# Blocks turned in squares of 32 by VectorE and put in order through HBM, in place of TensorE transposes, from the second pass's ninth block on

## What was changed

From block 24 on, a block is no longer transposed by TensorE. VectorE turns each 32x32 square of the gathered block into `turned`; four DMAs of the sync queue write it to a scratch tensor in HBM with the squares put in their transposed places, in runs of 32 numbers (128 bytes), and one DMA reads it back into `xt`, in runs of 128 numbers per tile, two tiles side by side. There are four buffers in SBUF and four in HBM. A block's read is issued behind the next block's writes. The turns stand ahead of tiles on VectorE, at places laid out beforehand. At the start, the second, third and fourth fold come later in the order (the last two behind the first tiles), and TensorE does 16 matmuls of the identity ahead of the first fold and 20 ahead of block 3's transpose.

```diff
+TURNED = BLOCKS + 8
 SINGLES = 8
-EVENTS = [("w", 0), ("x", (0,)), ("w", 1), ("x", (1,)), ("x", (2,)), ("w", 2), ("x", (3,)), ("x", (4,)), ("w", 3)]
-EVENTS += [("x", (b,)) for b in range(5, SINGLES)] + [("x", (b, b + 1)) for b in range(SINGLES, NB, 2)]
+EVENTS = [("w", 0), ("x", (0,)), ("w", 1), ("x", (1,)), ("x", (2,)), ("x", (3,)), ("x", (4,)), ("w", 2), ("x", (5,)),
+          ("w", 3), ("x", (6,)), ("x", (7,))]
+EVENTS += [("x", (b, b + 1)) for b in range(SINGLES, TURNED, 2)]
...
+YSLOTS = 4
...
     for i in range(NM):
-        while e < len(EVENTS) and e <= EVENT_OF[needs(i)]:
+        ahead = needs(min(i + 6, NM - 1))
+        while turn < NB and (turn <= ahead or (lands[turn] + 1 <= now and len(turns.get(i, ())) < 1)):
+            turns.setdefault(i, []).append(turn)
+            now = max(now, lands[turn])
+            turn += 1
+        while e < len(EVENTS) and e <= EVENT_OF.get(needs(i), -1):
...
-WARM_UPS = 0
+WARM_UPS = {0: 16, 5: 20}
...
+        turned = sb("turned", [P, YSLOTS, 2, P])
...
-            for p in range(NPASS):
+            def move_out(b):
+                k = tiles_in(b)
+                sp.wait_ge(turned_ready, TURN_OF[b] + 1)
+                if b - YSLOTS >= TURNED:
+                    sp.wait_ge(moved[b % YSLOTS], slot_count(b - YSLOTS, 16))
+                for q in range(4):
+                    sp.dma_start(squares[b % YSLOTS, :, :, 0:k, q, :].rearrange("k r t c -> r t k c"),
+                                 turned[32 * q:32 * q + 32, b % YSLOTS, 0:k, :].rearrange("r t (k c) -> r t k c", k=4),
+                                 ).then_inc(out_moved[b % YSLOTS], 16)
+
+            def move_in(b):
+                p, n = b // BLOCKS, b % BLOCKS
+                if XT_AFTER[p] is not None and n == 0:
+                    sp.wait_ge(prod_ready, last_macro(XT_AFTER[p]) + 1)
+                sp.wait_ge(out_moved[b % YSLOTS], slot_count(b, 64))
+                sp.dma_start(xt[:, n, XT_AT[p]:XT_AT[p] + PASS_ROWS[p]],
+                             squares[b % YSLOTS, :, :, 0:tiles_in(b), :, :].rearrange("k r t q c -> (k r) (t q c)"),
+                             ).then_inc(moved[b % YSLOTS], 16)
...
+            for b in range(TURNED, NB):
+                move_out(b)
+                if b > TURNED:
+                    move_in(b - 1)
+                if (b - 1) % BLOCKS == BLOCKS - 1:
+                    load_dense((b - 1) // BLOCKS - 1)
+            move_in(NB - 1)
+            for p in range(NPASS - 2, NPASS):
+                load_dense(p)
...
-                if b >= GSLOTS:
+                if GSLOTS <= b < GSLOTS + TURNED:
                     pool.wait_ge(tp_filled, EVENT_OF[b - GSLOTS] + 1)
+                elif b >= GSLOTS + TURNED:
+                    pool.wait_ge(turned_ready, TURN_OF[b - GSLOTS] + 1)
...
+                for _ in range(WARM_UPS.get(e, 0)):
+                    pe.matmul(acc[:, 0:P], ident[:], ident[:], start=True, stop=True)
...
-                if seen["x"] < needs(i):
-                    seen["x"] = needs(i)
-                    pe.wait_ge(tp_stored, EVENT_OF[needs(i)] + 1)
+                while seen["x"] < needs(i):
+                    seen["x"] += 1
+                    b = seen["x"]
+                    if b >= TURNED:
+                        pe.wait_ge(moved[b % YSLOTS], slot_count(b, 16))
+                    elif b == min(needs(i), TURNED - 1):
+                        pe.wait_ge(tp_stored, EVENT_OF[b] + 1)
...
+            def turn(b):
+                dve.wait_ge(block_in[b % GSLOTS], landed(b))
+                if b - YSLOTS >= TURNED:
+                    dve.wait_ge(out_moved[b % YSLOTS], slot_count(b - YSLOTS, 64))
+                k = tiles_in(b)
+                nc.vector.transpose(turned[:, b % YSLOTS, 0:k, :].rearrange("p t n -> p (t n)"),
+                                    gathered[b % GSLOTS][:, 0:k, :].rearrange("p t n -> p (t n)"),
+                                    ).then_inc(turned_ready, 1)
+
             for i in range(NM):
+                for b in TURNS_BEFORE.get(i, ()):
+                    turn(b)
...
+    squares = nc.dram_tensor("squares_dram", (YSLOTS, 4, 32, 2, 4, 32), F32, kind="Internal").ap()
```

More of the change, by code:

```diff
@@ L141, in last_macro, with slot_count @@
     return max(i for i in range(NM) if MACROS[i][0] == p)
+YSLOTS = 4
+def slot_count(b, each):
+    return each * sum(1 for i in range(TURNED, b + 1) if i % YSLOTS == b % YSLOTS)
 def event_places():
@@ L155, in due @@
         return lands[EVENTS[e][1][-1]] if EVENTS[e][0] == "x" else 0
-    def free(e, i):
-        p = None if EVENTS[e][0] != "x" else XT_AFTER[EVENTS[e][1][0] // BLOCKS]
-        return p is None or last_macro(p) < i
+    turns, turn = {}, TURNED
     for i in range(NM):
-        while e < len(EVENTS) and e <= EVENT_OF[needs(i)]:
+        ahead = needs(min(i + 6, NM - 1))
[4 more added lines that the diff above has]
+        while e < len(EVENTS) and e <= EVENT_OF.get(needs(i), -1):
             before.setdefault(i, []).append(e)
@@ L167, in event_places @@
         if i in SUMS_BEHIND:
-            if e < len(EVENTS) and due(e) <= now and free(e, i):
+            if e < len(EVENTS) and due(e) <= now:
                 pre.setdefault(i, []).append(e)
@@ L176, in event_places @@
                 e += 1
[L177 to L183, removed]
+    assert e == len(EVENTS) and turn == NB
+    return before, pre, post, turns
+EVENTS_BEFORE, EVENTS_PRE, EVENTS_POST, TURNS_BEFORE = event_places()
+PLACE = {EVENTS[e][1][-1]: i for i, es in EVENTS_BEFORE.items() for e in es if EVENTS[e][0] == "x"}
+PLACE |= {EVENTS[e][1][-1]: i + 1 for at in (EVENTS_PRE, EVENTS_POST) for i, es in at.items() for e in es}
+PLACE |= {b: i + 5 for i, bs in TURNS_BEFORE.items() for b in bs}
+TURN_OF = {b: n for n, b in enumerate(range(TURNED, NB))}
 MIX_USES = []
@@ L193 @@
 for n, (p, w, first, _) in enumerate(MIX_USES):
-    at = max(first - 6, PLACE[EVENT_OF[p * BLOCKS + 4 * w + 3]], MIX_USES[n - 2][3] + 1 if n > 1 else 0)
+    at = max(first - (6 if p else 1), PLACE[p * BLOCKS + 4 * w + 3], MIX_USES[n - 2][3] + 1 if n > 1 else 0)
     assert at <= first
@@ L202, with build @@
 K_HELD = {c: c - 2 for c in range(2, 2 + GSLOTS)}
-WARM_UPS = 0
+WARM_UPS = {0: 16, 5: 20}
 FOLD_BIAS_AT = 40
 TOWER_LOADS = 3
-def build(nc, dense_t, ids, tables, w_pair, b_pair, w1, w1t, b1, w2, b2, w3, kres_in, ident_in, sel_in, out):
+def build(nc, dense_t, ids, tables, w_pair, b_pair, w1, w1t, b1, w2, b2, w3, kres_in, ident_in, sel_in, squares, out):
     ctx = ExitStack()
@@ L260, in build @@
         block_in = [sem(f"block_in{i}") for i in range(GSLOTS)]
+        turned_ready = sem("turned_ready")
+        out_moved = [sem(f"out_moved{i}") for i in range(YSLOTS)]
+        moved = [sem(f"moved{i}") for i in range(YSLOTS)]
         tp_filled = sem("tp_filled")
@@ L304, in _, with load_dense @@
                 sp.dma_start(free_rows(w_eff, g), w1[row:row + FREE_ROWS, :]).then_inc(w_eff_in, 16)
-            for p in range(NPASS):
+            def move_out(b):
[15 more added lines that the diff above has]
+                             ).then_inc(moved[b % YSLOTS], 16)
+            def load_dense(p):
                 sp.wait_ge(pij_ready, QUARTERS * (p + 1))
@@ L392, in _ @@
             pe.wait_ge(ident_loaded, 16)
-            for _ in range(WARM_UPS):
-                pe.matmul(acc[:, 0:P], ident[:], ident[:], start=True, stop=True)
             for i in range(NM):
@@ L506, in store @@
                     p, n, k = what[0] // BLOCKS, what[0] % BLOCKS, len(what)
-                    if XT_AFTER[p] is not None:
-                        act.wait_ge(prod_ready, last_macro(XT_AFTER[p]) + 1)
                     last = copy(xt[:, n:n + k, XT_AT[p]:XT_AT[p] + PASS_ROWS[p]],
@@ L518, in mix @@
                     act.wait_ge(prod_ready, MIX_USES[n - 2][3] + 1)
-                act.wait_ge(tp_stored, EVENT_OF[p * BLOCKS + 4 * w + 3] + 1)
+                for b in range(p * BLOCKS + 4 * w, p * BLOCKS + 4 * w + 4):
+                    if b >= TURNED:
+                        act.wait_ge(moved[b % YSLOTS], slot_count(b, 16))
+                if b < TURNED:
+                    act.wait_ge(tp_stored, EVENT_OF[b] + 1)
                 rows = slice(XT_AT[p], XT_AT[p] + PASS_ROWS[p])
@@ L615 @@
     out = nc.dram_tensor("y_dram", (1, BATCH), F32, kind="ExternalOutput").ap()
+    squares = nc.dram_tensor("squares_dram", (YSLOTS, 4, 32, 2, 4, 32), F32, kind="Internal").ap()
     build(nc, d["dense_t"], d["ids"], [d[f"tbl_{f}"] for f in range(FIELDS)], d["w_pair"], d["b_pair"], d["w1"],
-          d["w1t"], d["b1"], d["w2"], d["b2"], d["w3"], d["kres"], d["ident"], d["sel"], out)
+          d["w1t"], d["b1"], d["w2"], d["b2"], d["w3"], d["kres"], d["ident"], d["sel"], squares, out)
     r = run_bass_kernel_spmd(nc, [arrays], core_ids=[0])
```

## The program it belongs to

```python
e = jnp.stack([tbl_f[ids[:, f]] for f in range(32)], axis=1)     # 1024 x 32 x 64
rows, cols = np.triu_indices(32, k=1)
pij = jnp.einsum('bpe,dpe,bpd->bp', e[:, rows], kernel, e[:, cols])
z = pij @ W.T + b                                                 # 1024 x 256
h = jnp.concatenate([z, dense_ctx], axis=1)                       # 1024 x 272
h = jnp.maximum(h @ W_top1 + b_top1, 0.0)                         # 1024 x 512
h = jnp.maximum(h @ W_top2 + b_top2, 0.0)                         # 1024 x 256
y = h @ W_top3                                                    # 1024 x 1
```

## The kernel as it stood

| | |
|---|---|
| time, median of 3 runs (lowest to highest) | 446.96 us (446.66 to 449.24) |
| the profiled execution's own time | 446.58 us |
| its span in the profile | 444.8 us |
| TensorE matmul busy | 426.6 us (96%) |
| TensorE weight load busy (overlaps) | 303.8 us (68%) |
| VectorE busy | 290.8 us (65%) |
| GpSimd busy | 242.5 us (55%) |
| ScalarE busy | 95.1 us (21%) |
| chain of waits that ended last, share on TensorE | 95% |

### Its profile

How to read it: one execution, slowest core, us unless ns; L and a number is a source line. 1 busy time by engine, 2 the same in 40 slices (tenths; PEclk the granted TensorE clock), 3 DMA queues, 4 the chain that set the end, 5 groups by cost and what they waited for, 6 DMA issues and landing times.

```text
span 444.8 us, 11662 instructions
## 1 busy us (share of the span) xinstructions
PE 426.6 (96%) x5208; PEld 303.8 (68%) x5208; DVE 290.8 (65%) x271; ACT 95.1 (21%) x223; POOL 242.5 (55%) x260
## 2 busy tenths in 40 slices
PE   3789999889999999999999999999999999999997
PEld 1258998657677777776777667777667789975442
DVE  0037777697777877778877877777778888860000
ACT  1222223130220060300300423013105022202122
POOL 5777777777777777777777777777700000000000
PEclk9879999999999999999999999999999999999999
DMA  6897111111111111111111111111100000000000
GB/s 190 302 310 250 29 28 31 29 28 28 27 27 28 28 28 30 28 28 29 28 27 27 27 29 30 27 30 27 28 9 0 4 3 3 3 3 2 0 0 0
DMA packets 13300, 19.83 MB, mean 45 GB/s; under 512 B 6114, under 2 KB 6962, under 8 KB 13251
## 3 DMA queue, kind: packets, MB, share of 16 engines
q0 software_dynamic: 8192, 8.40, 9.5%
q1 hardware_dynamic: 4514, 9.64, 6.4%
q10 hardware_dynamic: 544, 1.05, 0.7%
HBM read 19.07 MB, written 0.00 MB: 43 GB/s over the span
## 4 chain that ended last, share of the span: by engine, by line
PE 95%; ACT 2%; DMA 1%; DVE 1%; issue 1%; ACTq 0%
PE t_ps L369 52%; PE acc L387 26%; PE t_ps L416 9%; PE tp L344 5%; PE tp L349 3%; DMA pij<-w_dram 1%; ACT xt L500 1%; DVE prod L476 1%; ACT w_eff L500 1%; PE t_ps L445 0%; DVE b_fold L485 0%; DVE w1t_sb L482 0%; ACTq L212 0%; ACT kres L500 0%; ACTq L496 0%
## 5 line engine op out<-in xcount | busy, mean ns | idle before, releaser
L476 DVE TENSOR_TENSOR prod<-t_ps,xt 128x1024 f32<-128x1024 f32 (+1 forms) x248 | 270.7, 1149 | 95.9 <-PE t_ps L369 91.4
L327 POOL DMA_INDIRECT gathered<-tbl_dram,idx x256 | 242.3, 947 | 81.0 <-issue 77.1
L369 PE MATMUL t_ps<-xt,kres 64*128 64x256 f32 (+1 forms) x2480 | 237.3, 342 | 4.9 <-ACT xt L500 3.8
L369 PEld LDWEIGHTS t_ps<-xt,kres 64*128 64x128 f32 x2480 | 198.0, 189 | 41.2 <-issue 16.9
L387 PE MATMUL acc<-prod,sel 128*32 128x256 f32 (+1 forms) x2480 | 120.7, 339 | 0.0
L387 PEld LDWEIGHTS acc<-prod,sel 128*32 128x32 f32 x2480 | 69.6, 110 | 39.9 <-DVE prod L476 8.6
L500 ACT ACTIVATE xt<-tp 128x512 f32<-128x512 f32 (+2 forms) x44 | 21.2, 481 | 175.9 <-PE tp L344 175.8
L500 ACT ACTIVATE mixed<-xt 64x256 f32<-64x256 f32 (+2 forms) x140 | 55.3, 395 | 1.7
L500 ACT ACTIVATE pij<-acc 128x256 f32<-128x256 f32 (+1 forms) x20 | 6.8, 342 | 109.3 <-PE acc L387 109.3
L416 PE MATMUL t_ps<-pij,w_eff 128*128 128x512 f32 x64 | 28.0, 595 | 0.0
L344 PEld LDWEIGHTS tp<-ident,gathered 128*128 128x128 f32 x128 | 13.7, 141 | 20.7 <-issue 11.6
(11 more groups left out here) (10 smaller groups left out, 5.7 us busy)
## 6 DMA issues: line engine op xcount, KB each, us to landing
kres<-kres_dram SPq DMA_DIRECT2D x9, 768.0 KB, 5.9
gathered<-tbl_dram,idx POOLq DMA_INDIRECT x256, 2.5
pij<-w_pair_dram ACTq DMA_DIRECT2D x1, 512.0 KB, 4.1
pij<-w_dram ACTq DMA_DIRECT2D x1, 512.0 KB, 5.2
kres<-kres_dram SPq DMA_DIRECT2D x2, 256.0 KB, 5.6
kres<-kres_dram SPq DMA_DIRECT2D x1, 512.0 KB
w1t_sb<-w1t_dram SPq DMA_DIRECT2D x1, 512.0 KB
w_sb<-w_dram SPq DMA_DIRECT2D x1, 512.0 KB
```

What stands on the lines that cost most here:

```text
L327: pool.indirect_dma_start(out=gathered[b % GSLOTS][:, t, DIM * half:DIM * (half + 1)], out_offset=None, in_=tables[f], in_offset=bass.Indi ...
L369: mm = pe.matmul(t_ps[:, i % TBUFS, h, s * rows:(s + 1) * rows], kres[64 * h:64 * h + 64, (first + s) * P:(first + s + 1) * P], xt[64 * h: ...
L476: last = nc.vector.tensor_tensor(to[:, :, s:s + at, :], t[:, :, s:s + at, :], factors(i, s, at), ALU.mult)
```

## Timing with the edit

New time over old: 1.0145, so slower.

| | before | after |
|---|---|---|
| time, median | 447.82 us (446.66 to 449.24, 4 runs) | 453.25 us (452.37 to 455.25, 4 runs) |
| span of the profiled execution | 444.8 us | 450.6 us |
| TensorE busy | 426.6 us (96%) | 420.6 us (93%) |
| VectorE busy | 290.8 us (65%) | 308.0 us (68%) |
| ScalarE busy | 95.1 us (21%) | 80.4 us (18%) |

The kernel is slower: ratio 1.0145, 95% interval 1.0107 to 1.0184. TensorE is busy 6 us less and stands idle 11.8 us more.

What follows compares the result with a forecast made beforehand. The prediction took TensorE to bound the kernel from 40 us to the end (busy 96% of the span). Sum: 447 us less 17 us of removed transposes, start at 0, no or small stall, gives 430 us, range 422 to 441.

Steps and rivals of the forecast that it cites:

- Removed: 17 us: TensorE, 97 to 360 us: transposes of blocks 24 to 79 go, 16.6 us on 96 records, 17 us with waits for ScalarE's copy.
- Blocks 24 and 25 land near 87 and 92 us; a store and a load of 2.5 us each bring block 24 to 97 us, and the tiles want it near 98 us. No stall, or a small one.: Way through HBM at block 24, the first turned block: its latency was claimed to cost TensorE no stall or a small one.
- VectorE has room: Four tiles of a 256-row pass: TensorE 5.6 us, VectorE 4.6 us; 56 added turns of about 0.3 us each fit.
- The transfers as the limit, 478 us: Some 48 full blocks: HBM way of 6.6 us against 5.6 us adds about 48 us; slower by over 1% given 0.07.
- Start: 0, give or take 3 us: Kernel start: warm-up matmuls shorten the folds but take TensorE time themselves; net 0, give or take 3 us.

## Review

### Why the prediction was wrong

The forecast went from 447 us to 430 us (422 to 441). The kernel took 453.25 us against 447.82 us before, 1.45% more. The amount removed was nearly right; a wait that was put at nothing ate it, and more.

**The main cause.** A block's read from HBM stands in the sync queue behind the next block's writes, and these wait for the next block's turn. Where TensorE had to wait, that turn stands in VectorE's program only one to four tiles ahead of the tile that needs the first block, while from that turn to the first block's landing it is 5.4 us, four tiles of 1.4 us. TensorE therefore waited 14.1 us at six blocks (24 to 27, 38 and 39; 6.4 us at block 24), and ran the work behind three of these waits at a granted clock of 0.52 to 0.68, 5.9 us more. Together 20.0 us were lost. The transposes and the one wait for a copy that went with them were worth about 15.3 us, counted from start to start of the pieces around them in the trace before (20 events of 0.585 us, 8 of 0.37 us, 0.69 us). The difference is 4.7 us, and the traces lie 5.8 us apart. Of the 1.1 us between, 0.2 us are there before block 24's tile, and 0.3 us are a longer wait for VectorE just ahead of it (0.99 us in place of 0.66 us); the rest stays open. With only the order of the queue changed, each read of the second and third pass straight behind its own writes, the kernel took 433.76 us, and 0.9 us of the waits were left; with only the turns placed four tiles earlier it took 435.77 us, and no such wait was left. Both keep every turn and every byte.

**Removed: 17 us.** Right in kind, a little large. In the trace before, the pieces behind an event of four transposes start 0.585 us later, not the 0.66 us of its busy time; with the one wait it is 15.3 us in all. With the turns from the fourth pass on alone, 6.5 us came out where 7.7 us were worked out so. With each read straight behind its writes 12.9 us came out (446.68 to 433.76 us), with 0.9 us of the waits left in it.

**Blocks 24 and 25 land near 87 and 92 us; a store and a load of 2.5 us each bring block 24 to 97 us, and the tiles want it near 98 us. No stall, or a small one.** This is the step that failed. TensorE wanted block 24 at 98.7 us; it landed at 105.06 us, 8.1 us later than in this sum. The 97 us are 92 us and twice 2.5 us, so the sum seems to start at block 25's landing, as the order of the queue asks. It missed three things:

- The landing came about 3 us later. The 81 records by 100 us that the forecast took for gathers include four memsets; block 25's last gather was issued at 92.53 us, so that the block landed near 95 us (an estimate, with the 2.5 us of a gather's landing; with the turns placed four tiles earlier it was turned at 95.11 us).
- The next turn's place was taken as the landing of its gather. In VectorE's program products and the bias fold (2.5 us) stood between the two turns, and VectorE was busy 4.67 of 4.70 us from 94 to 98.7 us; block 25 was turned at 99.69 us, some 4.6 us behind its landing.
- Only block 24 was worked out. At blocks 25, 26, 27, 38 and 39 the same order cost another 7.7 us.

The store and the load were sized nearly right: 5.4 us from block 25's turn to block 24's landing, where 5.0 us were forecast (block 24's own writes had been issued from 91.6 to 95.0 us, well ahead of the read). A block's own way is longer: with the reads put straight behind the writes, block 25 took 8.4 us from turn to landing, of which the turn is 0.4 us, the issue of the first three writes 1.9 us, the last write up to its landing 4.0 us, and the read 2.0 us. The Trainium skill, "DMA: Bandwidth & Descriptors", section "Anatomy of one DMA", says of the GpSimd path that a DMA has a fixed cost of about 2 us, most of it until the last byte is confirmed as written; the read of block 24 took 2.33 us from issue to the tile's release here, on the sync queue, which agrees in size.

**What the wait does to the clock was left out.** The forecast put the stall at little or nothing, and nothing on the work behind it. After 6.4 us without work TensorE ran at 0.52 of its clock, and 40 records took 5.43 us that take 2.92 us at full clock. The Trainium skill, "TensorE: Matmul & The Clock Gate", section on oscillation in real kernels, tells of a kernel whose matmuls fall back to the slow clock at each wait for a DMA; this trace agrees at the waits of 6.4, 3.2 and 2.6 us, and behind the three of 1.04 us and less the granted clock was 1.00.

**VectorE has room.** Right on the whole: 56 turns took 22.0 us, 0.43 us for a block of 256 (0.3 us were estimated), and from 206 to 400 us TensorE had no gap although VectorE was busy 173 of 194 us. VectorE had no room from 94 to 98.7 us (4.67 of 4.70 us busy), where block 25's turn was due.

**The transfers as the limit, 478 us.** The forecast's way to the slow side was that a block's way through HBM takes more than the 5.6 us of the tiles that use it, so that the transfers set the pace. It was the wrong one. A block's way can take 8.4 us, but blocks overlap on it: the sync queue spent 3.1 us on a block (2.53 us for four writes, 0.60 us for the read). The DMA engines were busy 0.36 of the time from 97 to 360 us, no wait grew from block to block, and with earlier turns the same transfers ran without one wait of TensorE for them. The slower outcome came from latency and order, not from throughput.

**Start: 0, give or take 3 us.** Right: the folds went from 12.8 us to 7.8 us of busy time, the warm-up matmuls took 9.8 us, 5 of it before the first fold where the engine stood idle; the first tile started 0.15 us later. (Of the folds only the third and the fourth come later in the order; the second kept its place.)

### What to carry to other kernels

When a matmul is replaced by a way through other engines and queues, follow one item through the instruction order of each of them: what is issued ahead of its last transfer, and what that waits for. A software pipeline that issues the read of item b behind the store of item b + 1 is harmless where items run ahead, as in the fourth and fifth pass here, and makes item b wait for item b + 1 where they arrive just in time. If TensorE stands still for several microseconds, add to the wait what the lower clock costs behind it: here 5.9 us on 14.1 us.

### What the runs showed of the hardware

- Four writes of 32 KB in runs of 128 bytes cost the sync queue 0.61 us each to issue, one after the other; block 25's way out of SBUF and back took 8 us, with its read straight behind its writes. By TensorE and ScalarE the event for blocks 24 and 25 took 1.4 us (0.66 us for the transposes, 0.69 us of wait for the copy).
- A turn of 128x256 in float32 took VectorE 0.43 us; a product of 128x1024 took 1.14 us.
- A turn that stands ahead of its gather's landing holds up VectorE: with the turns four tiles earlier, one wait of 5.17 us on VectorE became 3.10 us on TensorE, and 32 records behind it took 6.68 us instead of 3.73 us at a clock that had fallen to 0.55.
